# Scores against the normalised rows themselves, 64 rows deep in two row tiles of TensorE

## The diff under test

The score of a query and a key is rewritten as a product of `Wq'Wk` applied to the query's normalised row with the key's own normalised row; feature 0 of a row is replaced by 1 and its weights folded away, which carries the biases. There is no key projection any more, and no `kh` and `kl`. The transposed rows `xT` of two images are kept, high and low, the even tiles of keys on partitions 0 to 63 and the odd ones on 64 to 127. A score product is 64 rows deep: each step issues three pairs of such products (high by high, low by high, high by low with the maximum in it), and the members of a pair lie in the two row tiles of TensorE and in two banks. A maxima entry `A` is one pair, high by high, that fills both banks of the ring, and one VectorE reduction reads both. The query projection has three products of 256 columns for each half. The row maxima are spread over all partitions by four products. The mask of zero features is computed once per image. GpSimd adds up the tap products, where VectorE did. The loops over groups and images are unrolled on every engine (those over experts stay), and the copies that the GpSimd scatters of rows needed inside the loop are gone, as are the scatters of a dummy first round.

```diff
-    PLAIN = ["", "", "", "aaa", "aaa", "aa", "a", "aaa", "aaa", "aaa", "aaa", "aaa", "aaa", "aaa", "aa", "", ""]
+    PLAIN = ["", "", "A", "AA", "A", "A", "A", "A", "AA", "A", "A", "AA", "A", "A", "A", "", ""]
...
-        "taps": ["", "", "tt", "tt", "ttaa", "aaaa", "", "taa", "aaaa", "taa", "aaaa", "taaa", "aaaa", "aaa", "aaaa", "", ""],
-        "keys": ["", "", "k", "a", "aak", "a", "a", "aaa", "k", "aaak", "aaak", "aaaa", "aak", "aaa", "ka", "aaak", "aaaaa"],
...
+        "taps": ["", "", "A", "A", "At", "At", "At", "A", "AtA", "At", "AtA", "At", "AtA", "At", "A", "", ""],
+        "keys": PLAIN,
...
-        "taps": {-1: "conv", 1: "q", 6: "post"},
-        "keys": {-1: "T0", 1: "q", 3: "T1", 5: "post", 7: "T2", 8: "T3", 9: "T4", 10: "T5", 11: "T6", 12: "T7"},
...
+        "taps": {0: "q", 1: "conv", 6: "post"},
+        "root": {0: "q", 5: "post", 12: "T0", 13: "T1", 14: "T2", 15: "T3"},
+        "keys": {0: "q", 1: "T4", 2: "T5", 3: "T6", 4: "T7", 6: "post", 9: "mask"},
...
-            with eng.Fori(0, B - 1) as b:
-                base = START + count["plain"] + b * ROUND
-                with eng.Fori(0, 2) as pair:
-                    for i in range(2):
...
+            base = START
+            for im in range(B):
+                more = im + 1 < B
+                for g in range(G):
+                    if g == 0:
+                        kind = "logits" if im else "plain"
+                    elif g <= 4:
+                        kind = "taps" if more else "plain"
+                    else:
+                        kind = (("norm", "root", "keys") if more else ("norm", "root", "last"))[g - 5]
+                    group(im, g, kind, base, more)
+                    base += count[kind]
+            finish(base)
 
...
+            def add_tap(im, i, base, p, kk):
+                w0, w1_ = tap_columns(kk)
+                mine = h[:, im % 2 * N + i * 8:im % 2 * N + i * 8 + 8, w0:w1_]
+                pool.wait_ge(a_used, base + p + 1)
+                if kk >= 2:
+                    pool.wait_ge(tap_added, (im * PCH + i) * ADDS + kk - 1)
+                pool.tensor_tensor(mine, mine, products[kk % 3][:, :, w0:w1_], ALU.add).then_inc(tap_added, 1)
...
+            pe.matmul(ps_m[:, 0:P], wqx[:, 0, :], wqx[:, 1, :], start=True, stop=True)
...
-            def q_product(t, g):
-                for part in range(2):
-                    mm = pe.matmul(ps_m[:], wq_p[:, part, :], xT[:, bass.ds(g * GQ, GQ)], start=(part == 0),
-                                   stop=(part == 1))
+            def u_product(t):
+                im, g = t // G, t % G
+                chunk = slice(g * GQ // 2, (g + 1) * GQ // 2)
+                out_m = ps_m[:].rearrange("p (m e s) -> p m e s", e=2, s=P)
+                for e in range(2):
+                    for i, (w, v) in enumerate(((0, 0), (1, 0), (0, 1))):
+                        mm = pe.matmul(out_m[:, :, e, :], wq_p[:, e, w, :], xT[:, im % 2, v, chunk], start=(i == 0), stop=(i == 2))
                 mm.then_inc(q_full, 1)
...
-            def a_product(base, p, par, a):
-                ring_free(base, p)
-                qt, kc = a % QT, a // QT
-                pe.matmul(ps_a[:, p % 2, :], q1[:, par, qt * P:(qt + 1) * P], kh[:, kc * 512:(kc + 1) * 512],
-                          start=True, stop=True).then_inc(a_full, 1)
+            HALVES = (slice(0, D), slice(D, P))
...
+            def a_products(base, p, t, a):
+                x = t // G % 2
+                qt, c = a % QT, a // QT
+                for half in range(2):
+                    ring_free(base, p + half)
+                for half, rows in enumerate(HALVES):
+                    pe.matmul(ps_a[:, (p + half) % 2, :], q1[rows, t % 2, qt * P:(qt + 1) * P],
+                              xT[rows, x, 0, c * 512:(c + 1) * 512], start=True, stop=True).then_inc(a_full, 1)
...
+            def mask_product(im):
+                for m in range(N // 2):
+                    for v in range(2):
+                        mm = pe.matmul(ps_m[:, 8 * m:8 * m + 8], xT[:, im % 2, v, m * P:(m + 1) * P], lw_p[:],
+                                       start=(v == 0), stop=(v == 1))
+                mm.then_inc(mask_full, 1)
...
                 pe.wait_ge(max_ready, t + 1)
-                pe.matmul(ps_m[D:D + QT, 0:P], rowmax[:], ident[:], start=True, stop=True).then_inc(mrow_full, 1)
+                for qt in range(QT):
+                    mm = pe.matmul(ps_m[:, qt * P:(qt + 1) * P], rowmax[:, qt:qt + 1].to_broadcast([P, P]), identr[:],
+                                   start=True, stop=True)
+                mm.then_inc(mrow_full, 1)
...
+            def group(im, g, kind, base, more):
...
                 for j in range(STEPS):
-                    if j >= LAG:
-                        lagged = (t0, j - LAG)
-                    else:
-                        lagged = None if first else (t0 - STEPS, STEPS - LAG + j)
...
-                    here = list(entries(kind, j))
+                    step = t * STEPS + j
+                    if step >= 2:
+                        pe.wait_ge(p_ready, step - 1)
+                    keys = slice(j * P, (j + 1) * P)
+                    for half, rows in enumerate(HALVES):
+                        pe.matmul(ps_s[:, 2 * (j % 2) + half, :], xT[rows, x, 0, keys], q1[rows, t % 2, :], start=True, stop=False)
+                    for half, rows in enumerate(HALVES):
+                        pe.matmul(ps_s[:, 2 * (j % 2) + half, :], xT[rows, x, 1, keys], q1[rows, t % 2, :], start=False, stop=False)
                     if j == 0:
-                        for n in range(2):
-                            pe.matmul(ps_s[:, n, :], kh[:, n * P:(n + 1) * P], q1[:, par, :], start=True, stop=False)
-                        pe.wait_ge(mrow_ready, im * G + g + 1)
-                    for i in range(4):
-                        if i < 2:
-                            n = 2 * j + i
-                            dst = ps_s[:, 2 * (j % 2) + i, :]
-                            if j > 0:
-                                pe.matmul(dst, kh[:, n * P:(n + 1) * P], q1[:, par, :], start=True, stop=False)
-                            mm = pe.matmul(dst, kl[:, n * P:(n + 1) * P], q2[:, par, :], start=False, stop=True)
-                            if i == 1:
-                                mm.then_inc(s_full, 1)
-                            if i == 1 and j == 0 and -1 in BANK[kind]:
-                                bank(im, g, par, kind, -1, None)
-                                last_bank = BANK[kind][-1]
-                        elif i == 2 and lagged is not None:
-                            if j == LAG and not first:
-                                pe.wait_ge(oT_ready, im * G + g)
-                            weigh(*lagged, im if first else None)
-                        if i == 1 and j in BANK[kind] and not (BANK[kind][j] == "post" and kind == "plain" and first):
-                            bank(im, g, par, kind, j, last_bank)
-                            last_bank = BANK[kind][j]
-                        if i < len(here):
-                            p, what, n = here[i]
-                            ring(im, g, par, kind, base, p, what, n)
-                    for p, what, n in here[4:]:
-                        ring(im, g, par, kind, base, p, what, n)
+                        if step >= LAG:
+                            weigh(step - LAG)
+                        pe.wait_ge(mrow_ready, t + 1)
+                    for half, rows in enumerate(HALVES):
+                        pe.matmul(ps_s[:, 2 * (j % 2) + half, :], xT[rows, x, 0, keys], q2[rows, t % 2, :],
+                                  start=False, stop=True).then_inc(s_full, 1)
+                    early, late = split_entries(kind, j)
+                    for p, what, n in early:
+                        ring(im, g, base, p, what, n)
+                    if j > 0 and step >= LAG:
+                        weigh(step - LAG)
+                    what = bank_at(kind, j, first, more)
+                    if what:
+                        pe.wait_ge(*m_read(im, g, last_bank))
+                        bank(im, g, what)
+                        last_bank = what
+                    for p, what, n in late:
+                        ring(im, g, base, p, what, n)
                     if kind == "logits" and j == CHOOSE:
-                        max_rows(im * G + g + 1)
-                if kind == "keys":
-                    here = list(entries(kind, STEPS))
-                    for i in range(2 * LAG):
-                        if i % 2 == 0:
-                            weigh(t0, STEPS - LAG + i // 2)
-                        if i < len(here):
-                            p, what, n = here[i]
-                            ring(im, g, par, kind, base, p, what, n)
+                        pe.wait_ge(*m_read(im, g, last_bank))
+                        max_rows(t + 1)
                 if kind not in ("last", "logits"):
-                    max_rows(im * G + g + 1)
```

(127 more changed lines are left out.)

571 lines of the change are left out of this document (238 added, 333 removed), and 3 rows, old and new, of tables (BANK, RING).

## The program it belongs to

```python
# tok: x is (4, 64, 64, 64)
y = relu(bn(einsum('oc,bchw->bohw', conv1_w, x) + conv1_b))
wdyn = einsum('ok,bkhw->bohw', conv2_w, y) + conv2_b          # 9 taps
out = einsum('bckhw,bkhw->bchw', unfold3x3(x), wdyn).reshape(b, h * w, c)
# attn, on layernorm(h), S = 4096, D = 64
q = src @ Wq.T + bq; k = src @ Wk.T + bk; v = src @ Wv.T + bv
mask = ((q[:, :, 0] != 0) & (k[:, :, 0] != 0))[:, :, None]
scores = where(mask, einsum('bid,bjd->bij', q, k) / 8, -1e9)
out = einsum('bij,bjd->bid', where(mask, softmax(scores), 0), v) @ Wo.T + bo
# ffn, on layernorm(h): one of 8 experts per token, at most CAP tokens each
hmid = relu(einsum('ecd,edf->ecf', buf, w1) + b1)
ybuf = einsum('ecf,efd->ecd', hmid, w2) + b2
# h = tok(x); h = h + attn(layernorm(h)); h = h + ffn(layernorm(h))
```

## Baseline

| what | value |
|---|---|
| median of three runs | 2152.43 us |
| the profiled execution | 2152.65 us, span 2150.9 us |
| TensorE matmul busy | 1819.0 us (85%) |
| VectorE busy | 1422.3 us (66%) |
| ScalarE busy | 745.9 us (35%) |
| GpSimd busy | 344.4 us (16%) |
| granted TensorE clock, mean | 0.938 of full speed |
| chain that ended last | TensorE 60%, VectorE 24%, issue 9% |

### Profiler output for the unedited kernel

How to read it: one execution, slowest core, us unless ns; L and a number is a source line. 1 busy time by engine, 2 the same in 40 slices (tenths; PEclk the granted TensorE clock), 3 DMA queues, 4 the chain that set the end, 5 groups by cost and what they waited for, 6 DMA issues and landing times.

```text
span 2150.9 us, 24855 instructions
## 1 busy us (share of the span) xinstructions
PE 1819.0 (85%) x7061; PEld 899.1 (42%) x7061; DVE 1422.3 (66%) x2517; ACT 745.9 (35%) x872; POOL 344.4 (16%) x371
## 2 busy tenths in 40 slices
PE   1549999999989999999899999999999999337774
PEld 0224444444444444444444444445444444223332
DVE  4866777777677777766777777666655563327775
ACT  0023333334443333344433333444443334113332
POOL 2600000000006000000050000000510000247776
PEclk9758999999999999999999999999999999569997
DMA  7010000100001001000000000000000000012220
GB/s 241 1 40 0 1 1 0 40 1 1 1 21 36 6 0 40 1 1 1 21 24 6 0 0 1 1 1 20 17 5 0 0 1 1 32 55 64 73 77 23
DMA packets 33162, 45.77 MB, mean 21 GB/s; under 512 B 19836, under 2 KB 21329, under 8 KB 31528
## 3 DMA queue, kind: packets, MB, share of 16 engines
q1 hardware_dynamic: 17796, 25.10, 4.2%
q0 software_dynamic: 10240, 8.80, 1.4%
q10 hardware_dynamic: 5028, 10.66, 1.4%
HBM read 20.91 MB, written 30.74 MB: 24 GB/s over the span
## 4 chain that ended last, share of the span: by engine, by line
PE 60%; DVE 24%; issue 9%; ACT 2%; POOL 2%; SPq 1%; DVEq 1%; DMA 1%; POOLq 0%; ACTq 0%
PE ps_o L659 17%; PE ps_a L575 12%; PE ps_s L755 8%; PE ps_s L756 8%; DVE mx L1186 6%; DVE h L1176 3%; PE ps_a L581 3%; PE ps_o L841 2%; PE ps_m L614 1%; PE ps_s L832 1%; PE ps_m L667 1%; POOL slots_x L496 1%; PE ps_a L821 1%; DVE ln_q L1090 1%; DVE q L1196 1%
## 5 line engine op out<-in xcount | busy, mean ns | idle before, releaser
L949 ACT ACTIVATE p<-ps_s 128x1024 f32<-128x1024 f32 x512 | 524.0, 1024 | 975.3 <-PE ps_s L756 975.0
L1186 DVE TENSOR_REDUCE mx<-ps_a 128x1 f32<-128x512 f32 x1024 | 685.5, 689 | 242.9 <-PE ps_a L575 235.1
L659 PE MATMUL ps_o<-p,xs 128*64 128x512 f32 x2048 | 557.0, 623 | 0.0
L575 PE MATMUL ps_a<-kh,q 128*128 128x512 f32 x1024 | 441.4, 454 | 67.9 <-DVE mx L1186 49.4
L756 PE MATMUL ps_s<-q,kl 128*128 128x512 f32 x1024 | 404.8, 400 | 3.3
L755 PE MATMUL ps_s<-q,kh 128*128 128x512 f32 x960 | 403.0, 420 | 0.5 <-ACT p L949 0.5
L575 PEld LDWEIGHTS ps_a<-kh,q 128*128 128x128 f32 x1024 | 186.0, 192 | 384.6 <-DVE mx L1186 293.6
L755 PEld LDWEIGHTS ps_s<-q,kh 128*128 128x128 f32 x960 | 181.8, 189 | 182.0 <-issue 99.8
L510 POOL COPY xw_now<-xw 128x780 f32 x16 | 13.5, 842 | 1357.7 <-DVE put_at L1290 1297.2
L756 PEld LDWEIGHTS ps_s<-q,kl 128*128 128x128 f32 x1024 | 192.3, 190 | 49.8 <-DVE q L1196 15.8
L659 PEld LDWEIGHTS ps_o<-p,xs 128*64 128x64 f32 x2048 | 102.1, 135 | 175.8 <-issue 166.2
(11 more groups left out here) (181 smaller groups left out, 1401.2 us busy)
## 6 DMA issues: line engine op xcount, KB each, us to landing
slots_x<-h ACTq DMA_DIRECT2D x16, 650.0 KB, 8.4
xhl<-slots_x SPq DMA_DIRECT2D x40, 260.0 KB, 2.7
xh<-in_x SPq DMA_DIRECT2D x8, 528.0 KB, 7.2
xc<-in_x SPq DMA_DIRECT2D x8, 512.0 KB, 8.8
out<-h SPq DMA_DIRECT2D x4, 1024.0 KB, 3.9
out<-p,add_at POOLq DMA_INDIRECT x160, 2.2
slots_x<-xw_now,put_now POOLq DMA_INDIRECT x96, 2.2
xs<-in_L_ffn_w SPq DMA_DIRECT2D x24, 64.0 KB
```

What stands on the lines that cost most here:

```text
L575: pe.matmul(ps_a[:, p % 2, :], q1[:, par, qt * P:(qt + 1) * P], kh[:, kc * 512:(kc + 1) * 512], start=True, stop=True).then_inc(a_full, 1)
L659: mm = pe.matmul(ps_o[D * i:D * (i + 1), :], xs[:, 2 * j + i, :], p32[:, j % R32, i * 512:(i + 1) * 512], start=(j == 0), stop=(j == STEPS ...
L949: act.activation(p32[:, j % R32, :], ps_s[:, 2 * (j % 2):2 * (j % 2) + 2, :], ACT.Exp, scale=SCALE).then_inc(p_ready, 1)
L1186: dve.tensor_reduce(mx[:, a % QT, a // QT:a // QT + 1], ps_a[:, p % 2, :], AX.X, ALU.max).then_inc(a_used, 1)
```

## Expected

TensorE was taken to bound the attention, with VectorE pacing it where maxima are dense. From 2152 us, savings of 235, 15, 25, 32 and 15 us and 30 us given back made about 1860 us; predicted 1865 us, range 1770 to 1970.

## On the chip

Change in run time: +3.5%.

The changed kernel takes 2227.0 us, the median of four runs (2223.2 to 2234.9), against 2152.7 us before: the ratio is 1.035 (95% interval 1.032 to 1.038), slower by 3.5%, where a time of 1865 us was forecast. The tables of after stand beside those of before.

The account below looks back on a forecast made before the run.

Parts of the forecast that it names:

- the sum: Whole kernel: 2152 - 235 - 15 + 30 - 25 - 32, with loop and wait overhead gone (-15), about 1860 us.
- 53 - 7.4 - 1 + 1: Attention group: measured 53 us, less 7.4 us of product slots and 1 us of waits, plus 1 us for projection and tile-shape changes.
- The row tiles save 7.4 us a group, 235 us: Attention on TensorE: paired row tiles run at once, saving 3.7 us a group in score products and 3.7 us in maxima.
- A pair entry now needs both banks free, so steps with two A wait about 1 us: Ring between TensorE and VectorE: steps with two maxima pairs were to wait about 1 us.
- 1 us of waits a group removed: Attention groups: shorter VectorE reductions and tap adds moved to GpSimd were to remove perhaps 1 us of waits each.
- The waits of 51.7 us in 300 us: Ring in the kernel before: most of some 6 us of waits a group read as waits for VectorE to free a bank.
- the adds that moved to GpSimd: Tap products: 256 adds of 0.68 us, 170 us, were to move from VectorE to GpSimd.
- The filter of the first image gets some 25 us shorter: Before attention: less VectorE work, with tap adds on GpSimd, was to shorten the first image's filter by some 25 us.
- The strongest way to the other side: Attention on TensorE: row tiles or weight loads do not overlap, six slots a step, about 2330 us; slower had chance 0.10.

## Review

### Why the prediction was wrong

The prediction said 1865 us, 13% faster; the kernel took 2227 us, 3.5% slower. Its mechanism of the row tiles held. What failed is the ring between TensorE and VectorE: the sum has no term for a ring in which one entry fills both banks.

**The main cause.** TensorE hands products to VectorE through a ring of two PSUM banks. An entry is a maxima pair (two products, each filling a bank), a tap (a product of the next image's filter, in one bank) or a gate logits product. The change fills both banks with one maxima entry and frees both with one VectorE reduction of 1.23 us. While that reduction runs TensorE has no bank to write, and while TensorE writes VectorE has nothing to reduce; TensorE takes its work in order, so scores and weighings behind the next ring entry wait too: in the trace the next score pair starts at 903.28 us, after a tap product that waited for a reduction until 902.62 us. With the same reduction cut in two and each bank waited for and freed by itself the kernel took 2061.3 us, 166 us less than with the change and 4.2% less than before it. With the reduction cut in two and both banks still freed together it took 2226.7 us, so the cause of these 166 us is the grain of the handover, and not the form of the reduction. In the trace of the changed kernel a maxima pair and the tap behind it take 3.49 us, of which VectorE works 1.91 us and idles the rest between two hand-overs.

The grain is not all of the error. The forecast was missed by 362 us. With the one joint reduction kept but cut to 64 of its 512 columns a bank the kernel took 1928.2 us, so 299 us hang on the reductions' length; 166 us of the miss come back by the grain alone. The last 63 us, from 1928.2 down to 1865 us, lie outside the reductions: about 20 us lie before the first exponential (25 us were forecast as saved, 3 us came), and a tap group then still took 48.4 us, where some 45.6 us follow from the prediction's terms (53 - 7.4 - 1 + 1). The rest was not traced to a cause. No run used another order of ring entries or a third bank.

**The row tiles save 7.4 us a group, 235 us: a slot of 0.23 us in each step, and 16 slots by maxima pairs.** Right in mechanism. Pairs of 64-row products start 0.23 us apart, as single 128-row products did. Maxima of 128 rows instead of pairs, with each bank waited for and freed by itself in both, cost 92 us, and 3.7 us in a plain group, half of the 7.4 us; part of that is changes between 64-row and 128-row products, which the kernel before did not have, so the size agrees partly by luck. Of the score pairs no experiment was made; in the traces a step of the last group, which has no ring entries, takes 1.90 us where it took 2.13 us, which bears out one slot of 0.23 us. The page "TensorEngine Tiling (Array Packing)" of the Trainium skill says under "Key Properties" that different tiles can load weights and multiply in parallel; the trace agrees: the two products of a pair start a few ns apart, and the next pair 0.23 us later.

**"A pair entry now needs both banks free, so steps with two A wait about 1 us" (an A is a maxima pair), against 1 us of waits a group removed.** This is the step that failed. The fact was seen, and a wait was named only for two pairs in one step, three of which stand in a plain group. The sum has no term even for that: it only takes 32 us of waits away. The trace gives 1.5 to 2.1 us for such a step, 5.0 us a plain group. Nothing was said of what stands beside a pair: each of the nine taps, and each of the logits entries, is now locked between two pairs. The cost of nine taps in a group, read as tap group less plain group, rose from 7.0 us (52.8 - 45.8) to 15.6 us (58.0 - 42.4), in twelve groups about 100 us; with each bank freed by itself it is 8.9 us (49.3 - 40.4). The three groups in which VectorE also does layer norms grew by 7 us each, 22 us; with each bank freed by itself they took 6 us more than before in all. Plain groups did get shorter, by 3.4 us, but 7.4 us was expected. A sum of VectorE's busy time hid all this: it fell by 211 us, and the kernel was slower. What counted was the round trip of the ring.

Two readings behind this step were off as well. The waits of 51.7 us in 300 us, taken as waits of TensorE, are those of its weight loads, which run beside products; the maxima products themselves stood idle for a reduction 10.5 us in that stretch, and TensorE was busy for 50.8 us of a tap group's 53 us, so there was little to remove. And the adds that moved to GpSimd are 128 (32 an image), 87 us, and not 256 and 170 us.

The Trainium skill, in "TensorEngine Tiling (Array Packing)" under "PSUM Bottleneck", says that tiling speeds up TensorE but not the reading of PSUM, which may then limit. The trace agrees: 1.23 us per pair on VectorE against a slot of 0.23 us on TensorE. It also advises there to read several tiles at once where they share a bank; here, with the tiles in two banks, reading both at once gave nothing by itself (2226.7 against 2227.0 us) and its joint release cost the 165 us.

**The clock.** It was taken as unchanged. Between the first and the last exponential of the attention TensorE was granted 1.2 instead of 2.4 GHz for 273 us in the changed kernel, for 38 us in the one before, for 121 us with each bank waited for and freed by itself, and for 38 us with the short reduction. It fell in stretches with many gaps on TensorE: in a tap group of the change, after a wait of 1.22 us and one of 0.87 us for VectorE, the weighing took 1.97 us instead of 1.08 us. Two neighbouring steps at or around the lower level took 5.57 and 5.90 us, two with the same ring entries at the higher one 4.50 and 4.32 us. By an estimate from these the loss is 1.6 us in a tap group if only the second step counts and at most 2.7 us if both do, so a third to a half of the some 5 us by which it grew. The waits came first there, and the clock fell after them; with each bank freed by itself the tap groups read in the trace ran at the full 2.4 GHz. How much of the 166 us is the clock was not measured. At half the clock no more than half of a stretch can be lost, and 152 us fewer were spent there, so it is at most 76 us (an estimate).

**The filter of the first image gets some 25 us shorter.** It did not. It ended at 108 us before and 109.5 us after. Its 32 additions (8 for each of four parts of the image) follow one another within a part, one takes 1.26 us on GpSimd against 0.67 us on VectorE, and VectorE's multiplications wait for them; with the additions back on VectorE the filter ended at 102.9 us. The maxima behind it, in an alternation with nothing to do beside it and at the lower clock, came 2.3 us apart, and the first exponential came 9 us later.

**The strongest way to the other side was that the row tiles do not overlap, 2330 us.** The kernel did get slower, but not by this cause: the row tiles overlap, and the handover to VectorE does not.

### What to carry to other kernels

Count a ring's overlap in entries that can be in flight: two banks filled by one entry and freed by one instruction are a ring of one. When a producer is made faster by writing two buffers at once, keep the waits and the releases per buffer, even if the consumer then needs two instructions; here, with 6% more reduction time, that was worth 166 us. And price such a change by the round trip of producer and consumer at every kind of neighbour in the order, not by the engines' busy sums.

### What the runs showed of the hardware that was not expected

Two VectorE reductions of 512 columns in a row take 1.29 us, where one of 1024 columns takes 1.23 us and a single one of 512 columns 0.69 us: back to back, the second adds 0.60 us. An addition of two SBUF operands of 504 columns took 1.26 us on GpSimd and 0.67 us on VectorE, and VectorE's own multiplications were not slower while GpSimd worked (684 to 686 ns, 682 ns before).
